# A kernel's first image prepared inside the block that prepares its weights and mask

### What does this kernel compute?

```python
def _gn(v, G=32, eps=1e-5):
    B_, C_, H_, W_ = v.shape
    g = v.reshape(B_, G, C_ // G, H_, W_)
    m = jnp.mean(g, axis=(2, 3, 4), keepdims=True)
    s = jnp.var(g, axis=(2, 3, 4), keepdims=True)
    return ((g - m) / jnp.sqrt(s + eps)).reshape(v.shape)
...
    # --- layer 0 (conv_attn_hybrid) ---
    x = x + _L0_conv_ref(_gn(x), L0_conv_mask)
    # --- layer 1 (conv_attn_hybrid) ---
    t = _to_tokens(x)
    t = t + _L1_attn_ref(_ln_t(t), L1_attn_W_qkv, L1_attn_b_qkv, L1_attn_W_proj, L1_attn_b_proj)
    t = t + _L1_ffn_ref(_ln_t(t), L1_ffn_gate_w, L1_ffn_gate_b, L1_ffn_weight1, L1_ffn_weight2)
    x = _from_tokens(t, x)
    return x
```

### Which lines change?

The block of the first image goes away. Its work is put into the setup block: the four loads of X are issued ahead of the loads of the weights, VectorE takes the channel statistics behind the weight copies and normalizes and splits the image ahead of the mask's box sums, TensorE forms the group statistics ahead of the product that turns the mask, ScalarE makes the shifted copies, and GpSimd clears the margins behind its constants. VectorE, TensorE and ScalarE still do the same instructions. `bound_logits` gets a placeholder so that its temporaries lie behind the kept parts of the image. The removed lines of the setup block come back among the added ones and are left out where the first "..." stands.

```diff
@@ -162,92 +162,6 @@
             return chain
 
 
-        with ExitStack() as tmp:
...
-        clear_all()
-        bound_logits(nc, sem, chain_of, ps, ones, wq, wk, bq, bk, bounded)
-        clear_all()
-
 
         def ln_tensor(pe):
 
@@ -466,20 +380,67 @@
                         ins = nc.scalar.activation(first.shifted[k][v][:, r], cols[:, r:r + LT * (ROWS - 1) + 1:LT], ACT.Copy)
                     ins.then_inc(sem("shifted_ready"), 1)
 
-        def first_image():
-
+        with ExitStack() as tmp:
+            tmp.enter_context(nc.sbuf_tensor("kept_parts", [P, first_bytes // 4], f32))
+            wqkv = tmp.enter_context(nc.sbuf_tensor("wqkv", [P, 3 * P], f32))
+            gw = tmp.enter_context(nc.sbuf_tensor("gw", [E, P], f32))
+            mrow = tmp.enter_context(nc.sbuf_tensor("mrow", [1, LOW, 256], f32))
+            mpad = tmp.enter_context(nc.sbuf_tensor("mpad", [P, PAD, PAD], f32))
+            mbox = tmp.enter_context(nc.sbuf_tensor("mbox", [P, PAD, LOW], f32))
             with nc.Block() as block:
                 @block.sync
                 def _(sp):
                     load_image(sp, slice(0, 1))
+                    sp.dma_start(wqkv[:], w_qkv).then_inc(sem("load"), 16)
+                    sp.dma_start(gw[:], gate_w).then_inc(sem("load"), 16)
+                    sp.dma_start(wp[:], w_proj).then_inc(sem("load"), 16)
+                    b3 = b_qkv.rearrange("(p k) -> p k", k=3)
+                    with nc.allow_non_contiguous_dma("128 bias values, once"):
+                        sp.dma_start(bq[:], b3[:, 0:1]).then_inc(sem("load"), 16)
+                        sp.dma_start(bk[:], b3[:, 1:2]).then_inc(sem("load"), 16)
+                        sp.dma_start(bv[:], b3[:, 2:3]).then_inc(sem("load"), 16)
+                        sp.dma_start(bp[:], b_proj.rearrange("(p k) -> p k", k=1)).then_inc(sem("load"), 16)
+                        sp.dma_start(bg[:], gate_b.rearrange("(p k) -> p k", k=1)).then_inc(sem("load"), 16)
+
+                    sp.dma_start(mrow[:], mask[0:1, 0, :, :].rearrange("a (r s) c -> a r s c", s=8)[:, :, 0, :]).then_inc(sem("load"), 16)
 
                 @block.gpsimd
                 def _(pool):
+                    chain = chain_of(pool, sem("chain_pool"))
+                    chain(nc.gpsimd.memset(ident[:], 0.0))
+                    chain(nc.gpsimd.affine_select(out=ident[:], in_=ident[:], compare_op=ALU.not_equal, fill=1.0,
+                                                  base=0, pattern=[[-1, P]], channel_multiplier=1))
+                    nc.gpsimd.memset(ones[:], 1.0).then_inc(sem("consts"), 1)
+                    chain(nc.gpsimd.memset(gmat[:], 1.0 / G))
+                    g3 = gmat[:].rearrange("p (g r) -> p g r", r=G)
+
+                    chain(nc.gpsimd.affine_select(out=g3, in_=g3, compare_op=ALU.is_ge, fill=0.0, base=0,
+                                                  pattern=[[-G, P // G], [0, G]], channel_multiplier=1))
+                    chain(nc.gpsimd.affine_select(out=g3, in_=g3, compare_op=ALU.is_ge, fill=0.0, base=G - 1,
+                                                  pattern=[[G, P // G], [0, G]], channel_multiplier=-1))
+                    chain(nc.gpsimd.memset(left[:], 1.0))
+                    for q in range(ROWS):
+                        chain(nc.gpsimd.memset(left[q * LOW:q * LOW + 1, :], 0.0))
+                    nc.gpsimd.memset(mpad[:], 0.0).then_inc(sem("consts"), 1)
                     clear_margins(pool)
 
                 @block.tensor
                 def _(pe):
+                    pe.wait_ge(sem("load"), 9 * 16)
+                    pe.wait_ge(sem("consts"), 2)
+                    pe.wait_ge(sem("chain_pool"), 6 + ROWS)
+                    nc.tensor.transpose(ps[:, 0, 0:E], gw[:], ident[0:E, 0:E]).then_inc(sem("tr"), 1)
+                    nc.tensor.matmul(ps[:, 3, 0:1], wp[:], bv[:], start=True, stop=True).then_inc(sem("tr"), 1)
+
+                    picked = mrow[:].rearrange("a r (c s) -> a r c s", s=8)[:, :, :, 0]
+                    for n in range(2):
+                        nc.tensor.matmul(ps[:, 1 + n, :], ones[0:1, :], picked[:, 16 * n:16 * n + 16, :],
+                                         start=True, stop=True).then_inc(sem("tr"), 1)
                     group_statistics(pe)
+                    pe.wait_ge(sem("mask_ready"), 1)
+                    for lt in range(LT):
+                        last = nc.tensor.matmul(ps[:, 4, lt:lt + 1], mm[0:1, lt * P:(lt + 1) * P], ones[0:1, 0:1], start=True, stop=True)
+                    last.then_inc(sem("mask_turned"), 1)
 
                 @block.scalar
                 def _(act):
@@ -489,10 +450,33 @@
                 @block.vector
                 def _(dve):
                     chain = chain_of(dve, sem("chain_dve"))
+                    dve.wait_ge(sem("load"), 9 * 16)
+                    w3 = wqkv[:].rearrange("p (n k) -> p n k", k=3)
+                    for k, w in enumerate((wq, wk, wv)):
+                        nc.vector.tensor_copy(w[:], w3[:, :, k]).then_inc(sem("ready_a"), 1)
+
+                    dve.wait_ge(sem("chain_pool"), 6 + ROWS)
+                    nc.vector.stream_shuffle(right[:], left[:], [(j + 1) % LOW for j in range(LOW)]).then_inc(sem("ready_a"), 1)
                     channel_statistics(dve, chain)
+                    dve.wait_ge(sem("tr"), 4)
+                    nc.vector.tensor_tensor(bp[:], ps[:, 3, 0:1], bp[:], ALU.add).then_inc(sem("ready_a"), 1)
                     group_variance(dve, chain)
                     normalize_channels(dve, chain)
-            clear_all()
+                    dve.wait_ge(sem("consts"), 2)
+                    nc.vector.tensor_copy(wgT[:], ps[:, 0, 0:E]).then_inc(sem("ready_a"), 1)
+                    chain(nc.vector.tensor_copy(mpad[:, 1:1 + LOW, 1:1 + LOW], ps[:, 1:3, :].rearrange("p n (r c) -> p (n r) c", c=LOW)))
+
+                    chain(nc.vector.tensor_tensor(mbox[:], mpad[:, :, 0:LOW], mpad[:, :, 1:1 + LOW], ALU.add))
+                    chain(nc.vector.tensor_tensor(mbox[:], mbox[:], mpad[:, :, 2:2 + LOW], ALU.add))
+                    by_tile = tile_order(mm[:])
+                    chain(nc.vector.tensor_tensor(by_tile, split_rows(mbox[:, 0:LOW, :]), split_rows(mbox[:, 1:1 + LOW, :]), ALU.add))
+                    chain(nc.vector.tensor_tensor(by_tile, by_tile, split_rows(mbox[:, 2:2 + LOW, :]), ALU.add))
+                    nc.vector.tensor_scalar(mm[:], mm[:], 0.0, None, ALU.is_equal).then_inc(sem("mask_ready"), 1)
+                    dve.wait_ge(sem("mask_turned"), 1)
+                    nc.vector.tensor_copy(mmT[:], ps[:, 4, 0:LT]).then_inc(sem("mask_kept"), 1)
+        clear_all()
+        bound_logits(nc, sem, chain_of, ps, ones, wq, wk, bq, bk, bounded, first_bytes)
+        clear_all()
 
         def route_to_experts(b, suffix):
 
@@ -629,7 +613,6 @@
                         clear_all()
                 route_to_experts(b, suffix)
 
-        first_image()
         flag = nc.values_load(bounded[0:1, 0:1], min_val=0, max_val=P)
         with nc.If(flag >= P):
             image_loop(True)
@@ -911,13 +894,14 @@
                                          ACT.Copy).then_inc(sem("moved_on"), 1)
 
 
-def bound_logits(nc, sem, chain_of, ps, ones, wq, wk, bq, bk, bounded):
+def bound_logits(nc, sem, chain_of, ps, ones, wq, wk, bq, bk, bounded, kept_bytes):
 
 
 
     with ExitStack() as tmp:
         def sbt(name, shape, dt=f32):
             return tmp.enter_context(nc.sbuf_tensor(name, shape, dt))
+        sbt("kept_while_bounding", [P, kept_bytes // 4])
         same = sbt("same", [P, P])
         gram = sbt("gram", [P, 2, P])
         square = sbt("square", [P, 2, P])
```

### Where does the old version spend its time?

How to read it: one execution, slowest core, us unless ns; L and a number is a source line. 1 busy time by engine, 2 the same in 40 slices (tenths; PEclk the granted TensorE clock), 3 DMA queues, 4 the chain that set the end, 5 groups by cost and what they waited for, 6 DMA issues and landing times. The chain is left out here.

```text
span 3412.2 us, 60506 instructions
## 1 busy us (share of the span) xinstructions
PE 3046.9 (89%) x25663; PEld 1390.6 (41%) x25663; DVE 2619.8 (77%) x2633; ACT 2426.5 (71%) x2974; POOL 232.5 (7%) x323
## 2 busy tenths in 40 slices
PE   4789999996978999998778999999687999999669
PEld 3644333333744333333654333333473433333345
DVE  4757899898557989988584899899675789989823
ACT  3319999995417999996533999998541999999510
POOL 1000000000000000000000000000000000000000
PEclk9899999997989999998789999999698999999779
DMA  0004565552001555554000555555100355555388
GB/s 29 1 0 87 117 129 119 125 125 81 1 0 45 125 114 128 126 117 115 14 0 1 117 126 123 121 126 108 63 1 0 81 114 126 126 117 126 85 312 338
DMA packets 66032, 325.12 MB, mean 95 GB/s; under 512 B 15488, under 2 KB 15904, under 8 KB 34512
## 3 DMA queue, kind: packets, MB, share of 16 engines
q0 software_dynamic: 36608, 251.67, 33.3%
q1 hardware_dynamic: 27984, 60.97, 5.2%
q10 hardware_dynamic: 1152, 8.39, 0.6%
HBM read 64.69 MB, written 21.43 MB: 25 GB/s over the span
## 5 line engine op out<-in xcount | busy, mean ns | idle before, releaser
L1271 DVE TENSOR_TENSOR S<-S,ring 128x2048 f32<-128x2048 f32 x736 | 1686.6, 2292 | 199.9 <-ACT ring L1250 152.5
L1250 ACT ACTIVATE ring<-ps 128x1536 f32<-128x1536 f32 x1024 | 1484.2, 1449 | 0.0
L1183 PE MATMUL ps<-ring,V 128*32 128x512 f32 x8192 | 1082.7, 604 | 12.5 <-DVE inverse_over_qlo L1279 12.5
L1248 ACT ACTIVATE ring<-ps 128x512 f32<-128x512 f32 x1024 | 613.9, 600 | 63.4 <-PE ps L1172 61.1
L1172 PEld LDWEIGHTS ps<-qhi,khi 32*128 32x128 f32 x4096 | 196.2, 182 | 873.6 <-ACT ring L1248 816.6
L1172 PE MATMUL ps<-qhi,khi 32*128 32x512 f32 x4096 | 518.8, 496 | 21.6 <-ACT ring L1248 13.3
L1172 PE MATMUL ps<-qlo,khi 32*128 32x512 f32 x4096 | 414.5, 391 | 0.0
L1172 PE MATMUL ps<-qhi,klo 32*128 32x512 f32 x4096 | 412.9, 391 | 0.0
L1183 PEld LDWEIGHTS ps<-ring,V 128*32 128x32 f32 x8192 | 165.7, 108 | 399.6 <-issue 361.7
L1157 POOL DMA_DIRECT2D M<-ring x192 | 161.4, 841 | 1450.7 <-ACT ring L1250 797.2
L849 PE MATMUL ps<-C,XT 128*128 128x512 f32 x512 | 220.8, 593 | 5.8 <-DVE C L765 5.8
(11 more groups left out here) (253 smaller groups left out, 2471.0 us busy)
## 6 DMA issues: line engine op xcount, KB each, us to landing
M<-ring POOLq DMA_DIRECT2D x224, 1024.0 KB, 7.3
W<-in_L_ffn_weight_dram POOLq DMA_DIRECT2D x16, 1024.0 KB, 8.8
W<-in_L_ffn_weight_dram SPq DMA_DIRECT2D x16, 1024.0 KB, 12.0
X<-in_x_dram SPq DMA_DIRECT2D x20, 512.0 KB, 5.7
t_scratch<-X SPq DMA_DIRECT2D x4, 2048.0 KB, 8.1
inverse_over_qlo<-zi_scratch SPq DMA_DIRECT2D x112, 64.0 KB, 4.7
tin<-t_scratch SPq DMA_DIRECT2D x3, 2048.0 KB, 12.4
out_dram<-tin ACTq DMA_DIRECT2D x6, 1024.0 KB, 3.9
```

The lines of the kernel that those rows point to most:

```text
L1183: last = nc.tensor.matmul(ps[h * D:(h + 1) * D, 7, :], V[:, kt, h * D:(h + 1) * D], PR[:, t % PBUFS, h * BANK:(h + 1) * BANK], start=(kt = ...
L1248: nc.scalar.activation(PR[:, t % PBUFS, 0:BANK], ps[:, 0, :], ACT.Exp, scale=SCALE1).then_inc(sem("exp_done"), 1)
L1250: nc.scalar.activation(PR[:, t % PBUFS, BANK:H * BANK], ps[:, s:s + 3, :].rearrange("p a n -> p (a n)"), ACT.Exp, scale=SCALE1).then_inc(s ...
L1271: nc.vector.tensor_tensor(dst, dst, PR[:, t % PBUFS, :], ALU.add).then_inc(sem("tile_added"), 1)
```

### How long did it take before?

| | us |
|---|---|
| median of 3 runs (lowest to highest) | 3408.56 (3405.87 to 3413.87) |
| profiled execution: its own time / its span | 3413.97 / 3412.2 |
| setup block, first engine's start to VectorE's last instruction | 0 to 23.84 |
| bounds block | 25.10 to 32.53 |
| first image's block | 34.01 to 59.24 |
| first instruction of the image loop | 61.17 |
| busy: TensorE, VectorE, ScalarE | 3046.9 (89%), 2619.8 (77%), 2426.5 (71%) |
| mean granted clock of TensorE | 0.938 of full speed |

### What did the forecast say?

Only the head was to change, its three blocks running serially with VectorE's chain ending setup: 36.3 us, plus 8.69 and 1.93, starts the loop at about 46.9 instead of 61.17 us, 14.3 less. Predicted 3394.3 us, from 3388.5 to 3400.5.

### What happened to the run time?

The edit hardly moved the run time (-0.17%).

| | before | after |
|---|---|---|
| median of 14 runs each (lowest to highest), us | 3407.51 (3402.45 to 3414.36) | 3403.47 (3396.33 to 3405.14) |
| ratio after to before | | 0.9983, 95% interval 0.9975 to 0.9991 |
| profiled execution: its own time / its span, us | 3413.97 / 3412.2 | 3396.33 / 3394.5 |

The kernel is 0.17% faster, 5.8 us by the ratio (3.1 to 8.5 us by its interval), where 14.3 us were forecast. The profiled execution of after is the fastest of its 14, so that the difference of the two spans, 17.7 us, is not the gain.

What follows compares the result with a forecast made beforehand.

Steps and rivals of the forecast that it cites:

- setup grows to 36.3 us: Setup block: X and weights in at 10.5 us, then VectorE's 0.62, 5.08, 8.91 and 11.15 us end it at 36.3 us.
- the loop starts 14.3 us earlier: End of the head: 8.69 us of bounds and 1.93 us into the loop follow setup; start at 46.9 instead of 61.17 us.
- the loop itself is unchanged: Image loop behind the head: claimed unchanged, so the 14.3 us gained in the head come off the whole time.
- The head: Program before the image loop: three blocks one behind another; the first image's block (34.01 to 59.24 us) and a 1.48 us barrier go.
- The weights, behind X in the queue: Setup's loads: weights issued 1.76 us later, sharing the queue with X, in at 10.5 us instead of 7.81.
- The statistics: VectorE in setup, behind 0.62 us of weight copies: 5.08 us, twice the row's four.
- the mask's matrix products and ScalarE's shifted copies: Setup: the products' 4.26 us of waiting disappears under the statistics, the shifted copies under the mask's sums.
- The way to the other side that was named: TensorE's throttle: less rest in the head lowers mean clock 0.938 by 0.007, about 23 us more, 3417; chance of slower 0.03.

### Why the forecast of 14.3 us was too large

The forecast: setup grows to 36.3 us, the loop starts 14.3 us earlier, "the loop itself is unchanged", so the time falls from 3408.6 to 3394.3 us. Measured was a ratio of 0.9983 (0.9975 to 0.9991), 5.8 us less.

**The head was right.** The weights, behind X in the queue, were in at 11.35 us where 10.5 was estimated, an error of 0.85 us. The statistics took 4.83 us (5.08 forecast), the mask's matrix products and ScalarE's shifted copies disappeared as forecast, setup ended at 36.64 us, the errors partly cancelling, and the loop's first matmul moved from 61.38 to 47.73 us. That is 13.65 us.

**The step that failed is that the unchanged loop would take the same time.** Its lines were the same and its time was not: some 7.9 us of the 13.65 (5.2 to 10.6 by the interval) were lost behind the head. The main cause is that the change shifted ScalarE's instruction stream, which made each self-attention about half a microsecond shorter: with the half microsecond put back, in two ways, the kernel took 0.9966 and 0.9968 of the time before instead of 0.9983, which is 5.1 to 5.8 us of the 7.9. What the traces show of the way from the one to the other has three links:

1. ScalarE stands still for 0.23 us twice in a self-attention, 256 of its own instructions apart, waiting for nothing that the profile shows. The change moved these places by two instructions, nearer to a wait that hides most of them: a self-attention at full clock takes 519.8 us instead of 520.35. With three tiny copies added to ScalarE's stream ahead of the loop, the places moved back and the 520.35 us came back.
2. With the shorter self-attention TensorE's clock stands at 1.2 GHz in the first 14 us of many of the self-attentions that follow. In the traces of the changed kernel and of its two variants that only delay the loop's start, all with 519.8 us, five of the nine self-attentions of images two to four were granted half the clock there and took 523.6 to 523.7 us. In the traces of the kernel before and of the four variants with 520.0 to 520.35 us, none of fifteen was.
3. In the same traces the images two to four, from the start of the second to that of the experts, took 2416.5 to 2419.5 us with the shorter self-attention and 2411.7 to 2412.3 us with the longer, 6.3 us more on average. A disturbed second or third image took 802.2 to 803.0 us from start to start, an undisturbed one 798.2 to 799.1, which in the three traces that have both is 3.6 to 4.6 us apart.

The size does not follow from these links alone. In the first image the clock did the reverse: its self-attention was disturbed in all five traces with the longer self-attention (523.9 to 524.6 us) and took 519.8, 522.3 and 522.3 us in the three others, whose first image was 3.8 us shorter on average (799.4 instead of 803.2 us from start to start). Over four images the traces thus show 2.5 us of loss. They are one execution of each kernel, that of the changed kernel its fastest of 14, and the experts' time differs between them too, from 129.9 to 136.3 us. Some 2 us of the loss are left even with the half microsecond put back, and stay unexplained.

The proof is by adding work. With 0.5 us of VectorE work added to the end of every self-attention, and ScalarE's idle places left where they were, the changed kernel took 0.9966 (0.9954 to 0.9979) of the time before, 11.6 us less; with the three copies added, 0.9968 (0.9955 to 0.9980), 10.9 us less. These intervals overlap that of the changed kernel, 0.9975 to 0.9991, a little; what carries the verdict is that both came out within 0.0002 of what had been worked out from the half microsecond, that the disturbed images from the second on are gone from both traces, and that the two variants that only delayed the loop kept the shorter self-attention and lost 4.5 and 6.6 us behind the head.

**The way to the other side that was named** was a lower mean clock because the head rests TensorE less. The clock was indeed lower, 0.937 on average over the runs of the changed kernel against 0.939 for the one before, and among its 14 runs time and clock go together: 3396.3 and 3397.7 us at 0.939, 3404.7 us at 0.935. But rest in the head isn't the main reason: with 13 us put back in which VectorE alone worked, so that the loop started at 61.35 us as before, the kernel took 1.0013 (1.0004 to 1.0022) of the time before and not the same. That a part of the loss came from there is within the intervals.

**What looked like the cause and is not** is the table load of ScalarE that the change brings to the head of every image, because the loop is now entered with another table than the one it is left with. It takes 1.28 us four times. Added to the kernel before, it cost nothing (0.9995, 0.9986 to 1.0004). Taking it out of the changed kernel did remove the loss (0.9968), but that edit also shifted ScalarE's stream, to a self-attention of 520.0 us; the three copies removed the loss with the loads in place.

How the half microsecond turns into the fall of the clock is shown only in part. The clock falls at the end of each image and rises again in the first microseconds of the next. In the first 5 us from an image's first matmul it was granted 0.50 in each of the nineteen undisturbed images two to four of all traces, and 0.64 to 0.71 in each of the five disturbed ones, 210 us before their self-attention. The fall before it lay 33.95 to 34.61 us ahead of that first matmul in the five and 34.75 to 35.75 us in the nineteen, so that less than half a microsecond separates the nearest of the two kinds. Just ahead of the self-attention they look alike: the clock had risen 23.92 us before it in an undisturbed third image (the kernel before) and 23.48 us before it in a disturbed one (the changed kernel), both at full clock until then, and TensorE then stood idle for 1.94 us at the barrier in both. No run moved the distance between the fall and the image's start by itself, so the last link is an observation and not a test.

The Trainium skill, page "TensorE: Matmul & The Clock Gate", section "Part 1: The HAM clock gate", says that the same kernel shows different numbers of slow matmuls from run to run, depending on the gate's phase at its start, and that the time spent at the lower clock at first costs under 1% of a typical span. The traces here agree in size, with 3.6 to 4.6 us in a disturbed image of some 800, but here an edit and not the run alone decides which of the cases comes often. The same skill's page "Runtime: NRT & Kernel Launch", section "Instruction fetch mechanics", says that an engine's instructions are brought in by blocks of 256 and that crossing a block is mostly hidden; the two idle stretches lie 256 instructions apart, which agrees, and 0.23 us of each can be seen. That the fetch is what ScalarE stands still for was not tried.

### What carries over to other kernels?

Work moved in a prologue is read well from the prologue's rows: the chain of each block, end to end, gave 14.3 us for 13.65 measured. Before adding "and the rest is unchanged", compare what the rest's stages last at full clock and where its clock stands low: the loop here, whose TensorE loses its clock in every round, answered a shift of 0.5 us with rounds that were 3.6 to 4.6 us longer, a good part of a small gain. When a sure saving arrives only in part, try a delay of that size in the loop, or a few idle instructions ahead of it on the engine that shifted, before looking for a lost wait.

### What did the runs show of the hardware that was not expected?

- Three instructions of 0.39 us together, in a wait of ScalarE in a block that runs once, changed the length of an unedited stage, hundreds of microseconds later and in every round, by 0.5 us, through the place where ScalarE stands still for 0.23 us.
- An undisturbed second or third image took 798.2 to 799.1 us from start to start in all traces, with a self-attention of 519.8 us as with one of 520.35: the half microsecond saved in it did not come out of the round.
- Work added in a loop made the kernel faster: 0.5 us more in each image, and 0.9966 instead of 0.9983 of the time before.
- Which function table ScalarE holds when a loop is entered decides whether the loop loads one in every round: 1.28 us each, here without a cost that could be measured (0.9995, 0.9986 to 1.0004, when added to the kernel before), at a place where ScalarE stood still for 6.8 us anyway.
